# Two pairs of batches through each expert at once, in the first half of the experts

## The chip, the cores and the metric

The kernel runs on one core of a Trainium2 chip. The metric is the time of one execution on the device, in microseconds, as the median of several runs. The profiler also records single executions, engine by engine; the rows below come from one of these. Engines: PE is TensorE (matrix products), PEld its weight loads, DVE is VectorE, ACT is ScalarE, POOL is GpSimd, SP is SyncE, which here only issues transfers.

## The reference

One decoder layer on x of 8 batches by 128 tokens by 256 channels, in float32: an attention with low-rank updates, a mixing by long convolutions, and a layer of experts, each with a residual sum and a normalisation of the token's 256 channels behind it. The change lies in the third part:

```python
x = _layernorm(x + _L0_attn_ref(x, ...))
x = _layernorm(x + _L0_xattn_ref(x, ...))
x = _layernorm(x + _L0_ffn_ref(x, wg, w1, w2))

def _L0_ffn_ref(x, wg, w1, w2):               # 8 experts, hidden size 128, 4 experts chosen for a token
    gate = xt @ wg
    top_val, top_idx = jax.lax.top_k(gate, 4)
    gs = jax.nn.softmax(top_val)
    gs_eff = 1 + gs - stop_gradient(gs)
    h = relu(einsum('nd,ehd->neh', xt, w1))    # all experts, all tokens
    out_all = einsum('neh,eoh->neo', h, w2)
    ...                                        # sum of the chosen experts' rows, each times gs_eff
```

## The kernel before

The program is one instruction list for each engine, written out by hand; the lists meet at counting semaphores (`wait_ge` waits until a counter has reached a number, `then_inc` raises it). Nothing reorders a list, so the order of the calls is the order of the work.

The experts are worked on in 32 units of two batches (256 tokens), numbered k. Before, k = 8p + e: pair p of batches (0 to 3), expert e (0 to 7); all eight experts for pair 0, then for pair 1, and so on. A unit goes through five steps, each on its engine:

- `hidden` (PE, line 1288): six matmuls of 256 columns, two blocks of channels by three passes (`passes`, line 1281: low part times high, high times low, high times high, since a float32 factor is split in two parts), into one of two PSUM banks (`ps_hidden`, banks 3 and 4).
- `relu` (ACT, line 392): reads the bank twice, into hT and, rounded, into hT_hi.
- `split_hidden` (POOL, line 603): hT_lo = hT - hT_hi.
- `expert` (PE, line 1300): six matmuls of 256 columns, into one of four banks.
- `combine` (DVE, line 959): adds the result, times the token's weight of this expert, to x2, one instruction for each batch.

PE's list keeps `hidden` two units ahead of `expert` (`AHEAD = 2`). There are four buffers for hT, so `relu(k)` and `split_hidden(k)` wait for `expert(k - 4)`, and `expert(k)` for `combine(k - 4)`, which frees its bank.

Into this stream other work is woven. For batches 0 to 3 the input of the experts is there at its start; that of batches 4 to 7 is made meanwhile: DVE's statistics (`variances`), ACT's `log_variance` and `guess_root` (the inverse root from a logarithm and an exponential), a Newton step on DVE (`root_here`), ACT's `x2_norm(1)` (line 368), PE's transposes `turn_x2(1)` (line 1246), ACT's copies `x2T_out(1)` (line 377), POOL's `split_x2T` and PE's gate products `gate_rows(1, ...)` (lines 1257 and 1261). From the gates DVE computes the weights (`gate_order`, `gate_rank`, `gate_soft`, `gate_weight`, lines 914 to 956); POOL gives it one difference, `gates_apart` (line 615).

When a pair is through all its experts, it is normalised and stored: statistics on DVE, `log_variance` and `guess_root` on ACT, `inverse_roots` and `final_offsets` on POOL (six small instructions, lines 466 to 472, 623 and 625), `final_norm` on ACT (line 384), then the store. Before, this goes on three times with two batches each, for pairs 0, 1 and 2; the last pair has its own code on DVE. In each engine's list the steps stand between given units: `ROOT_AT` (POOL, behind the split of a pair's eighth unit), `GUESS_AT` (ACT, ahead of the relu of its sixth).

Of the kernel before, what the change touches and what calls it, by code (L numbers as in the profile page):

```python
# [21 lines left out]
B = 8  # L22
# [24 lines left out]
ROOT_AT, GUESS_AT = 7, 5  # L47
# [4 lines left out]
AHEAD = 2  # L52
FFN_W = C * E * HID + E * D
# [6 lines left out]
def program(nc, x, xT, ctx_rows, ctx_cols, WT, lora_mats, bqk, bvo, skip_bias, toep, ffnT, wgT, consts, out):  # L60
    with ExitStack() as stack:
# [57 lines left out]
        final_offset = sb("final_offset", [S, 2])  # L119
# [88 lines left out]
        def w2(t, e):  # L208
            return t[:, C * E * HID + e * D:C * E * HID + (e + 1) * D]

# [45 lines left out]
        def _(act):  # L256
# [123 lines left out]
            def final_norm(p):  # L380

                act.wait_ge(final_at, p + 1)
                for u in range(2):
                    nc.scalar.activation(final[:, 2 * p + u], x2[:, 2 * p + u], ACT.Identity, bias=final_offset[:, u:u + 1],
                                         scale=rstd[:, u:u + 1]).then_inc(final_ready, 1)
# [5 lines left out]
            def relu(k, e, first=False):  # L391

                act.wait_ge(h_done, k + 1)
                if not first:

                    act.wait_ge(h_split, k - HID_BUFS + 1)
                    act.wait_ge(expert_done, k - HID_BUFS + 1)
                for t in (hT, hT_hi):
                    nc.scalar.activation(t[:, e % HID_BUFS], ps_hidden[e % 2][:, 0:2 * S], ACT.Relu).then_inc(h_ready, 1)  # L399
# [10 lines left out]
            relu(E + 1, 1)  # L410
            x2_norm(1)
            relu(E + 2, 2)
            relu(E + 3, 3)
            relu(E + 4, 4)
            x2T_out(1)
            log_variance(B + 2, 2)
            guess_root(B + 2, 2)
            for k in range(E + 5, E * B // 2):
                if k > 2 * E and k % E == (GUESS_AT if k < E * (B // 2 - 1) else LAST_GUESS_AT):
                    log_variance(B + 1 + k // E, 2)  # L420
                    guess_root(B + 1 + k // E, 2)
                relu(k, k % E)
                if k == 2 * E:
                    gate_exponent(1)
                if k % E == 1 and k > E + 1:
                    final_norm(k // E - 2)
            final_norm(B // 2 - 2)
            log_variance(B + B // 2 + 1, 2, 2)
            guess_root(B + B // 2 + 1, 2, 2)
# [5 lines left out]
        def _(pool):  # L435
# [166 lines left out]
            def split_hidden(k, e, first=False):  # L602
                pool.wait_ge(h_ready, 2 * k + 2)
                if not first:
                    pool.wait_ge(expert_done, k - HID_BUFS + 1)
                u = e % HID_BUFS
# [11 lines left out]
            def final_offsets(p):  # L618

                pool.wait_ge(newton, ROOT_ONE * B + ROOT_MANY * (p + 2))  # L620
                if p > 0:
                    pool.wait_ge(final_ready, 2 * p)
                nc.gpsimd.tensor_tensor(final_offset[:], moments[:, 0:2, 0], rstd[:, 0:2], ALU.mult).then_inc(final_mean, 1)
                pool.wait_ge(final_mean, p + 1)
                nc.gpsimd.tensor_tensor(final_offset[:], final_offset[:], minus_one[:, 0:2], ALU.mult).then_inc(final_at, 1)
# [4 lines left out]
            for e in range(E):  # L630
                split_hidden(e, e, e < HID_BUFS)
            split_hidden(E, 0)
            split_hidden(E + 1, 1)
            split_hidden(E + 2, 2)
            split_hidden(E + 3, 3)
            split_hidden(E + 4, 4)
# [784 lines left out]
```

## Time and profile before

| | |
|---|---|
| median of 3 runs | 193.56 us (193.46 to 195.04) |
| the profiled execution, whole | 193.25 us |
| its span on the core | 191.2 us |
| experts, from the first `hidden` to the end of the last `expert` | 132.3 to about 185 us of the span |
| PE busy | 179.7 us, 94% |
| DVE, POOL, ACT busy | 151.4, 123.7, 110.3 us |

Times in the rows are microseconds from the span's start. A timeline row gives start, length, engine, line, operation, output and inputs, and how many instructions it merges; in square brackets stands the idle time before it and what ended that. A matmul's printed length reaches past the start of the next one, since they overlap in the array; its pace is read from start to start.

### The profile page before, as it was taken

What the parts mean: (1) busy time and instruction counts of PE and PEld (TensorE: products, weight loads), DVE (VectorE), ACT (ScalarE), POOL (GpSimd) and SP (SyncE); (2) the same over time, 40 slices, a digit from 0 to 9 for tenths busy, and PEclk for the clock granted to TensorE, in tenths of its full rate; (3) what the DMA queues carried; (4) which work ended last, traced back from release to release, by engine and by line L of the source; (5) the groups of instructions that cost most, each with busy time, mean ns of one, the idle gap of its engine ahead of it and who ended that gap; (6) DMA issues with size and microseconds to landing.
All of it is one profiled execution on the core that took longest, in us unless ns stands there. A gap on an engine that the chain in (4) does not pass through costs nothing.

```text
span 191.2 us, 4283 instructions
## 1 busy us (share of the span) xinstructions
PE 179.7 (94%) x1298; PEld 137.8 (72%) x1298; DVE 151.4 (79%) x356; ACT 110.3 (58%) x443; POOL 123.7 (65%) x183
## 2 busy tenths in 40 slices
PE   7899999999999999899999999899999999899960
PEld 6656677777777777566666565457999999899950
DVE  0463758688888888995999999999799976996883
ACT  3269889998989897862243000045345783555530
POOL 2034353649494949698879999898554567747540
PEclk9999999999999999999999999999999999999998
DMA  4699910310000003302123333310000000101011
GB/s 122 180 337 376 376 49 5 110 29 5 0 2 3 0 5 93 129 27 58 55 84 93 98 110 87 103 62 0 0 3 0 0 5 2 57 3 45 10 55 55
DMA packets 10900, 13.53 MB, mean 71 GB/s; under 512 B 1536, under 2 KB 9856, under 8 KB 10496
## 3 DMA queue, kind: packets, MB, share of 16 engines
q1 hardware_dynamic: 10224, 13.02, 21.1%
q10 hardware_dynamic: 656, 0.27, 0.5%
q8 instruction: 10, 0.16, 0.3%
q14 instruction: 10, 0.08, 0.1%
HBM read 12.24 MB, written 1.05 MB: 69 GB/s over the span
## 4 chain that ended last, share of the span: by engine, by line
PE 68%; DVE 16%; issue 4%; ACT 3%; DMA 2%; POOL 2%; DVEq 2%; SPq 1%; POOLq 0%
PE bank L1094 8%; PE bank L1284 8%; PE bank L1102 7%; PE bank L1286 7%; PE bank L1285 7%; PE bank L1067 7%; DVE z L779 6%; PE bank L1158 5%; DVE vT L788 5%; PE bank L1116 4%; PE bank L1137 3%; PE bank L1078 3%; ACT probs L278 2%; PE bank L1159 2%; DMA xT_sb<-in_xT 2%
## 5 line engine op out<-in xcount | busy, mean ns | idle before, releaser
L278 ACT ACTIVATE probs<-bank,bound 128x128 f32<-128x128 f32 x128 | 45.6, 384 | 6.7 <-DVE bound L722 6.1
L1158 PE MATMUL bank<-kv,toep_sb 128*128 128x512 f32 x64 | 33.1, 598 | 0.8 <-DVE z L779 0.8
L493 POOL TENSOR_TENSOR kv<-vT,ctx_c 128x512 f32<-128x512 f32 (+1 forms) x32 | 33.5, 1074 | 0.0
L607 POOL TENSOR_TENSOR hT_lo<-probs,hT_hi 128x256 fp32r<-128x256 f32 x32 | 23.4, 741 | 13.9 <-PE bank L1286 7.4
L447 POOL TENSOR_TENSOR kM<-kT,const_sb 128x512 f32<-128x512 f32 x15 | 15.8, 1053 | 25.4 <-ACT kT L270 25.4
L722 DVE TENSOR_REDUCE bound<-bank 128x4 f32<-128x512 f32 x32 | 20.6, 686 | 13.6 <-PE bank L1094 13.6
L278 ACT ACTIVATION_READ_ACCUMULATOR probs<-bank,bound 128x1 f32 x128 | 28.6, 224 | 0.0
L966 DVE SCALAR_TENSOR_TENSOR x_sb<-bank,weight,x_sb 128x256 f32<-128x256 f32 x58 | 24.5, 476 | 4.2 <-PE bank L1286 4.2
L1159 PEld LDWEIGHTS bank<-kv,toep_sb 128*128 128x128 f32 x64 | 12.2, 190 | 15.3 <-issue 15.3
L779 DVE TENSOR_TENSOR z<-bank,ctx_c 128x512 f32<-128x512 f32 x32 | 21.2, 684 | 1.3 <-PE bank L1159 0.3
L399 ACT ACTIVATE probs<-bank 128x256 f32<-128x256 f32 x32 | 12.2, 380 | 16.7 <-PE bank L1286 16.6
L788 DVE TENSOR_REDUCE vT<-z 128x64 f32<-128x512 f32 x32 | 20.9, 675 | 0.0
L1102 PE MATMUL bank<-const_sb,probs 128*128 128x128 f32 x128 | 19.8, 277 | 0.8 <-ACT probs L278 0.7
L299 ACT ACTIVATE logs<-nw_h 128x1 f32<-128x1 f32 (+2 forms) x14 | 3.3, 233 | 28.9 <-DVE nw_h L671 28.9
L1284 PE MATMUL bank<-ffn_hi,hT_lo 128*128 128x256 f32 x64 | 18.6, 291 | 1.0 <-POOL hT_lo L607 0.7
L1094 PE MATMUL bank<-kM,qT 64*128 64x512 f32 x64 | 18.1, 640 | 1.4 <-ACT kT L270 0.8
L1159 PE MATMUL bank<-kv,toep_sb 128*128 128x256 f32 x64 | 19.1, 380 | 0.0
L1284 PE MATMUL bank<-x2T_hi,ffn_lo 128*128 128x256 f32 x64 | 18.4, 288 | 0.0
L1286 PE MATMUL bank<-ffn_hi,hT_hi 128*128 128x256 f32 x64 | 18.0, 281 | 0.0
L1285 PE MATMUL bank<-x2T_lo,ffn_hi 128*128 128x256 f32 x64 | 17.9, 280 | 0.0
L1285 PE MATMUL bank<-ffn_lo,hT_hi 128*128 128x256 f32 x64 | 17.9, 280 | 0.0
L1286 PE MATMUL bank<-x2T_hi,ffn_hi 128*128 128x256 f32 x64 | 17.8, 278 | 0.0
(121 smaller groups left out, 417.1 us busy)
## 6 DMA issues: line engine op xcount, KB each, us to landing
toep_sb<-in_toep SPq DMA_DIRECT2D x32, 128.0 KB, 2.0
ffn_sb<-in_ffnT SPq DMA_DIRECT2D x2, 1024.0 KB, 9.0
xT_sb<-in_xT SPq DMA_DIRECT2D x8, 128.0 KB, 5.7
x_sb<-in_x SPq DMA_DIRECT2D x1, 1024.0 KB, 7.5
ctx_r<-in_ctx_rows SPq DMA_DIRECT2D x1, 1024.0 KB, 9.6
ctx_c<-in_ctx_cols SPq DMA_DIRECT2D x1, 1024.0 KB, 12.4
out<-x SPq DMA_DIRECT2D x7, 128.0 KB, 1.7
w_sb<-in_WT SPq DMA_DIRECT2D x2, 256.0 KB, 4.3
```

Source lines behind the costliest of these rows:

```text
L278: ins = nc.scalar.activation(probs[:, c, t, r * S:(r + 1) * S], ps_heads[c][t][:, r * S:(r + 1) * S], ACT.Exp, bias=bound[:, c, t, r:r + 1 ...
L493: nc.gpsimd.tensor_tensor(kv[:, slot].rearrange("p (m j i) -> p m j i", i=CH, j=CH), at(vT).unsqueeze(2).to_broadcast(shape), at(ctx_c).un ...
L779: nc.vector.tensor_tensor(z[:, par % 2].rearrange("p (m j i) -> p m j i", i=CH, j=CH), ps_conv[par][:].rearrange("p (m j i) -> p m j i", i ...
L788: nc.vector.tensor_reduce(mixT[:, half(n), :, bass.ds(CH * h, CH)].rearrange("p b c i -> p (b c) i"), z[:, par % 2].rearrange("p (m j i) - ...
L966: nc.vector.scalar_tensor_tensor(out=row(x2, 2 * p + u), in0=ps_expert[e % EXPERT_BUFS][:, u * D:(u + 1) * D], scalar=row(weight, 2 * p + ...
L1094: mm(ps_heads[c][t][:], qT[rows, b % 2, c], kM[rows, b % 2, c].rearrange("p w s -> p (w s)"), start=True, stop=True).then_inc(scores_done, 1)
L1102: last = turn_block(ps_heads[c][t][:, r * S:(r + 1) * S], probs[:, c, t, r * S:(r + 1) * S], ident)
L1158: mm(ps_conv[slot][:], near, kv[:, slot], start=True, stop=False)
L1159: mm(chunk(ps_conv[slot][:], 1), far, chunk(kv[:, slot], 0), start=False, stop=True).then_inc(conv_done, 1)
L1284: mm(out, lo, rhs_hi, start=start, stop=False)
L1285: mm(out, hi, rhs_lo, start=False, stop=False)
L1286: return mm(out, hi, rhs_hi, start=False, stop=stop)
```

## The change

In the first half of the experts' work the units are numbered anew. For k below 16, unit k is pair k % 2 and expert k // 2: both pairs of batches 0 to 3 go through expert 0, then through expert 1, and so on. For k from 16 on the numbering is as before. Experts 2 to 7 of the first half get their first layer by `hidden_both`: six matmuls of 512 columns, which fill a whole bank; `relu` then reads the halves of the bank as units 2e and 2e + 1. Experts 0 and 1 keep products of 256 columns (`hidden(0)`, `hidden(2)`, later `hidden(1)`, `hidden(3)`). The final norms of batches 0 to 3 are made with one set of statistics, roots and offsets, four wide, instead of two sets two wide.

```diff
-ROOT_AT, GUESS_AT = 7, 5
+ROOT_AT, GUESS_AT = 7, 6
+UNITS = E * B // 2
+PAIRED = UNITS // HALVES
+NARROW = 2
+        def unit(k):
+            return (k % 2, k // 2) if k < PAIRED else (k // E, k % E)
+        def hidden_part(k):
+            p, e = unit(k)
+            at = 2 * S * p if k < PAIRED else 0
+            return ps_hidden[e % 2][:, at:at + 2 * S]
...
 ACT
-            for e in range(E):
-                relu(e, e, e < HID_BUFS)
-                if e == 1:
-                    gate_exponent(0)
-            relu(E, 0)
+            relu(0)
+            relu(2)
+            gate_exponent(0)
+            relu(1)
+            relu(3)
+            for k in range(4, E + 1):
+                relu(k)
             log_variance(B + 1, HB)
             guess_root(B + 1, HB)
...
-            log_variance(B + 2, 2)
-            guess_root(B + 2, 2)
...
+                if k == PAIRED + GUESS_AT:
+                    log_variance(B + 2, HB)
+                    guess_root(B + 2, HB)
+                relu(k)
...
+                if k == PAIRED + E + 1:
+                    final_norm(0, 0, 2)
+                if k == PAIRED + E + 2:
+                    final_norm(0, 2, 2, 2)
...
 POOL
+            def split_hidden(k):
+                pool.wait_ge(h_ready, 2 * (2 * NARROW if 0 < k < 2 * NARROW - 1 else k + 1))
...
+            for k in (0, 2, 1, 3):
+                split_hidden(k)
...
+                if k == PAIRED + ROOT_AT:
+                    inverse_roots(B + 2, ROOT_ONE * B + ROOT_MANY, HB)
+                    final_offsets(0, HB)
...
 DVE
-            dve.wait_ge(x2_ready, B)
-            statistics([x2[:, 0], x2[:, 1]])
...
             gate_soft(1)
             gate_weight(1)
-            for p in range(2, B // 2):
-                for e in range(E if p < B // 2 - 1 else WHOLE):
-                    combine(p, e)
-                    if e == 0:
-                        dve.wait_ge(final_at, p - 1)
-                        statistics([x2[:, 2 * p - 2], x2[:, 2 * p - 1]])
+            dve.wait_ge(x2_ready, B)
+            combine(PAIRED)
+            for b in range(2):
+                dve.wait_ge(combined, 2 * (PAIRED - 2) + b + 1)
+                nc.vector.bn_stats(stats[:, b], x2[:, b])
+            combine(PAIRED + 1)
+            for b in range(2, HB):
+                ...
+            combine(PAIRED + 2)
+            variances(HB)
+            for k in range(PAIRED + 3, PAIRED + E + 1):
+                combine(k)
...
 PE
+            def hidden_both(e):
+                pe.wait_ge(h_ready, 6 if e == 2 else 4 * (e - 1))
+                first_layer(ps_hidden[e % 2][:], e, slice(0, HB * S))
...
+                pe.wait_ge(h_split, 3 if k == 1 else k + 1)      # in expert(k)
...
+            hidden(1)
+            hidden(3)
+            expert(0)
+            hidden_both(2)
+            expert(1)
+            expert(2)
+            pe.wait_ge(gating, 1)
+            expert(3)
+            for e in range(2, E - 1):
+                hidden_both(e + 1)
+                expert(2 * e)
+                if e == 5:
+                    turn_x2(1)
+                expert(2 * e + 1)
+            gate_rows(1, 0, 2)
+            hidden(PAIRED)
+            gate_rows(1, 2, 2)
+            expert(PAIRED - 2)
+            hidden(PAIRED + 1)
+            expert(PAIRED - 1)
+            for k in range(PAIRED, PAIRED + E + WHOLE):
+                hidden(k + AHEAD)
+                expert(k)
```

Three places show what this does to the lists; lines of the changed kernel are some 20 to 35 higher.

PE, changed kernel, the end of expert 0's second unit and what stands around it (bank 3 is written by `hidden_both(2)`, banks 1 and 2 by `expert(1)` and `expert(2)`); of each six matmuls the first stands here:

```order
L1318 MATMUL bank0<-ffn_hi,hT_lo 128x256 [waits h_split]
...
L1318 MATMUL bank3<-x2T_hi,ffn_lo 128x512 [waits h_ready]
...
L1318 MATMUL bank1<-ffn_hi,hT_lo 128x256 [waits h_split]
...
L1318 MATMUL bank2<-ffn_hi,hT_lo 128x256 [waits h_split]
...
L1318 MATMUL bank5<-ffn_hi,hT_lo 128x256 [waits h_split,gating]
```

One wide product now stands where two narrow ones were spread over two units, and two `expert` follow it.

POOL, before, from the gates' difference of batches 4 to 7 to the splits of units 16 and on:

```order
L607 TENSOR_TENSOR hT_lo<-probs,hT_hi 128x256 [waits expert_done,h_ready] x2
L615 TENSOR_TENSOR apart<-gate 128x256 [waits gating]
L466 TENSOR_TENSOR nw_a<-rstd 128x2 [waits guessed]
L468 TENSOR_TENSOR nw_a<-nw_a,nw_h 128x2 [waits newton]
L470 TENSOR_TENSOR nw_a<-nw_a,three_halves 128x2 [waits newton]
L472 TENSOR_TENSOR rstd<-rstd,nw_a 128x2 [waits newton]
L623 TENSOR_TENSOR final_offset<-moments,rstd 128x2 [waits newton]
L625 TENSOR_TENSOR final_offset<-final_offset,minus_one 128x2 [waits final_mean]
L607 TENSOR_TENSOR hT_lo<-probs,hT_hi 128x256 [waits expert_done,h_ready] x8
```

and the same place in the changed kernel:

```order
L631 TENSOR_TENSOR hT_lo<-probs,hT_hi 128x256 [waits expert_done,h_ready] x2
L639 TENSOR_TENSOR apart<-gate 128x256 [waits gating]
L631 TENSOR_TENSOR hT_lo<-probs,hT_hi 128x256 [waits expert_done,h_ready] x8
L490 TENSOR_TENSOR nw_a<-rstd 128x4 [waits guessed]
L492 TENSOR_TENSOR nw_a<-nw_a,nw_h 128x4 [waits newton]
```

The six small instructions have moved from ahead of the split of unit 16 to behind that of unit 23.

DVE, changed kernel, from the weights of batches 4 to 7 (ahead of these rows) to the variances of batches 0 to 3; x_sb is the tile that holds x2, banks 0, 1 and 2 are `combine` of units 16, 17 and 18:

```order
L980 TENSOR_TENSOR weight<-weight,chosen 128x32 [waits gating]
L991 SCALAR_TENSOR_TENSOR x_sb<-bank0,weight,x_sb 128x256 [waits expert_done,combined,x2_ready,gating]
...
L1026 BN_STATS stats<-x_sb 128x6 [waits combined] x2
L991 SCALAR_TENSOR_TENSOR x_sb<-bank1,weight,x_sb 128x256 [waits combined,expert_done]
...
L1030 BN_STATS stats<-x_sb 128x6 [waits combined] x2
L991 SCALAR_TENSOR_TENSOR x_sb<-bank2,weight,x_sb 128x256 [waits combined,expert_done]
...
L693 BN_AGGR moments<-stats 128x2 x4
L695 TENSOR_SCALAR nw_h<-moments 128x4
```

Its reader on ACT, in the changed kernel (the relu ahead is that of unit 21, the relu behind that of unit 22):

```order
L419 ACTIVATE hT_hi<-bank4 128x256
L318 ACTIVATE logs<-nw_h 128x4 [waits var_ready]
L323 ACTIVATE rstd<-logs 128x4 [waits logged]
L419 ACTIVATE probs<-bank3 128x256 [waits expert_done,h_split,h_done]
L419 ACTIVATE hT_hi<-bank3 128x256
```

Before, DVE took the statistics of batches 0 and 1 ahead of `combine(8)` and those of batches 2 and 3 behind `combine(16)`, and ACT's two logarithms stood ahead of `relu(13)` and `relu(21)`.

## Rows read from the trace of the kernel before

**Rows 1.** The page: busy time by engine; the chain that ended last, by engine.

```profile
PE 179.7 (94%) x1298; PEld 137.8 (72%) x1298; DVE 151.4 (79%) x356; ACT 110.3 (58%) x443; POOL 123.7 (65%) x183
...
PE 68%; DVE 16%; issue 4%; ACT 3%; DMA 2%; POOL 2%; DVEq 2%; SPq 1%; POOLq 0%
```

**Rows 2.** Timeline of PE: the experts' start, the pace, the stall.

```profile
137.09 0.28 PE L1286 MATMUL bank<-x2T_hi,ffn_hi 128*128 128x256 f32 x1
137.42 0.39 PE L1284 MATMUL bank<-ffn_hi,hT_lo 128*128 128x256 f32 x1
...
152.57 1.04 PE L1246 MATMUL bank<-const_sb,x_sb 128*128 128x128 f32 x8
153.36 0.37 PE L1284 MATMUL bank<-x2T_hi,ffn_lo 128*128 128x256 f32 x1
...
159.41 0.17 PE L1257 MATMUL bank<-wg_parts,x2T_hi 128*128 128x16 f32 x1
...
160.22 0.37 PE L1284 MATMUL bank<-ffn_hi,hT_lo 128*128 128x256 f32 x1
...
163.01 0.28 PE L1286 MATMUL bank<-x2T_hi,ffn_hi 128*128 128x256 f32 x1
164.01 0.39 PE L1284 MATMUL bank<-ffn_hi,hT_lo 128*128 128x256 f32 x1 [0.72 <-POOL hT_lo L607]
...
172.53 0.28 PE L1284 MATMUL bank<-ffn_hi,hT_lo 128*128 128x256 f32 x1
...
180.23 0.28 PE L1284 MATMUL bank<-x2T_hi,ffn_lo 128*128 128x256 f32 x1
```

**Rows 3.** Windows: length, busy us by engine, granted PE clock, DMA share, GB/s.

```profile
160.00:164.00 4.00, 3.29 (x28) 3.09 (x27) 3.46 (x10) 1.86 (x6) 2.90 (x9) 1.00 0.00 0
```

**Rows 4.** Timeline of POOL: splits, the gates' difference.

```profile
146.88 0.74 POOL L607 TENSOR_TENSOR hT_lo<-probs,hT_hi 128x256 fp32r<-128x256 f32 x1 [0.66 <-PE bank L1286]
...
160.71 0.61 POOL L615 TENSOR_TENSOR apart<-gate 128x256 f32<-128x256 f32 x1 [1.12 <-DVE gate L914]
...
163.23 1.42 POOL L607 TENSOR_TENSOR hT_lo<-probs,hT_hi 128x256 fp32r<-128x256 f32 x2
```

**Rows 5.** Timeline of ACT: relus, the norm of batches 4 to 7, a logarithm.

```profile
137.41 0.38 ACT L399 ACTIVATE probs<-bank 128x256 f32<-128x256 f32 x1 [0.43 <-PE bank L1286]
...
146.14 0.38 ACT L399 ACTIVATE probs<-bank 128x256 f32<-128x256 f32 x1 [0.74 <-PE bank L1286]
...
148.26 2.08 ACT L368 ACTIVATE x_sb<-x_sb,offset,rstd 128x256 f32<-128x256 f32 x4
150.25 0.36 ACT L399 ACTIVATE probs<-bank 128x256 f32<-128x256 f32 x1
...
168.66 0.20 ACT L299 ACTIVATE logs<-nw_h 128x2 f32<-128x2 f32 x1 [0.87 <-DVE nw_h L671]
...
169.01 0.37 ACT L399 ACTIVATE probs<-bank 128x256 f32<-128x256 f32 x1
```

**Rows 6.** Timeline of DVE: a combine and variances; the gates' chain; statistics.

```profile
143.91 0.87 DVE L966 SCALAR_TENSOR_TENSOR x_sb<-bank,weight,x_sb 128x256 f32<-128x256 f32 x2
...
145.32 0.17 DVE L671 TENSOR_SCALAR nw_h<-moments 128x4 f32<-128x4 f32 x1
...
160.41 0.23 DVE L914 TENSOR_REDUCE gate<-bank 128x32 f32<-128x64 f32 x1 [1.51 <-PE bank L1257]
...
164.10 0.58 DVE L938 TENSOR_SCALAR chosen<-rank 128x32 f32<-128x32 f32 x1
164.60 0.18 DVE L940 SCALAR_TENSOR_TENSOR soft<-rank,soft 128x32 f32<-128x32 f32 x1
...
165.25 0.55 DVE L951 TENSOR_TENSOR soft<-soft,total 128x32 f32<-128x32 f32 x1
...
166.29 0.88 DVE L966 SCALAR_TENSOR_TENSOR x_sb<-bank,weight,x_sb 128x256 f32<-128x256 f32 x2
167.26 0.75 DVE L661 BATCH_NORM_STATS2 stats<-x_sb 128x6 f32<-128x256 f32 x2
```

More of the change, by code:

```diff
@@ L378, in x2T_out, with final_norm @@
                                        ps_turn[q][:].rearrange("p (b c s) -> p c b s", b=2, c=C)).then_inc(x2T_ready, 1)
[L380 to L385, printed above, removed]
+            def final_norm(call, first, count, at=0):
+                act.wait_ge(final_at, call + 1)
+                for u in range(count):
+                    nc.scalar.activation(final[:, first + u], x2[:, first + u], ACT.Identity,
+                                         bias=final_offset[:, at + u:at + u + 1], scale=rstd[:, at + u:at + u + 1]
+                                         ).then_inc(final_ready, 1)
             def gate_exponent(n):
@@ L389, in gate_exponent, with relu @@
                 nc.scalar.activation(soft[:, half(n)], soft[:, half(n)], ACT.Exp).then_inc(gate_exp, 1)
-            def relu(k, e, first=False):
-                act.wait_ge(h_done, k + 1)
-                if not first:
+            def relu(k):
+                act.wait_ge(h_done, hidden_count(k))
+                if k >= HID_BUFS:
                     act.wait_ge(h_split, k - HID_BUFS + 1)
@@ L957, in gate_weight, with combine @@
                 settled(n, 13)
-            def combine(p, e, first=False):
-                k = E * p + e
+            def combine(k):
+                p, e = unit(k)
+                since = 2 if k < PAIRED else 1
                 dve.wait_ge(expert_done, k + 1)
                 for u in range(2):
-                    if not first:
-                        dve.wait_ge(combined, 2 * k + u - 1)
+                    if k >= 2:
+                        dve.wait_ge(combined, 2 * (k - since) + u + 1)
                     nc.vector.scalar_tensor_tensor(
-                        out=row(x2, 2 * p + u), in0=ps_expert[e % EXPERT_BUFS][:, u * D:(u + 1) * D],
+                        out=row(x2, 2 * p + u), in0=ps_expert[k % EXPERT_BUFS][:, u * D:(u + 1) * D],
                         scalar=row(weight, 2 * p + u)[:, e:e + 1], in1=row(x2, 2 * p + u),
@@ L978, in _ @@
             nc.vector.bn_stats(stats[:, 1], x2[:, HB + 1])
-            for e in range(E):
-                combine(0, e, e == 0)
-                if e < 2:
-                    nc.vector.bn_stats(stats[:, e + 2], x2[:, HB + e + 2])
-                if e == 2:
+            for k in range(E):
+                combine(k)
+                if k < 2:
+                    nc.vector.bn_stats(stats[:, k + 2], x2[:, HB + k + 2])
+                if k == 2:
                     variances(HB)
-                if e == 4:
+                if k == 4:
                     root_here(B + 1, HB)
@@ L1311, in _ @@
             pe.wait_ge(w_lo_ready, W_PARTS)
-            hidden(0, 0, True)
-            hidden(0, 1, True)
+            pe.wait_ge(x2T_split, 1)
+            hidden(0)
+            hidden(2)
             pe.wait_ge(z_ready, 2 * NH - CONV_BUFS + 1)
```

150 lines of the change are left out of this document (66 added, 84 removed).

## The prediction

> **What bounds the kernel now.** I read the page first: PE is busy for 94% of the span, and 68% of the chain that ended last runs over it [rows 1]. Then PE's timeline, for the stretch in which the change lies. From 172.53, the start of `expert(22)`, to 180.23, the start of `hidden(30)`, stand eleven blocks of six matmuls: 7.70 us for 66, or 0.1167 each and 0.70 a block [rows 2]. So PE runs there without a pause, and a stretch gets shorter only by fewer or shorter matmuls, or by a stall taken away. Third, the stalls. The large one lies at 163.01 to 164.01: 1.00 us from one matmul's start to the next where 0.12 is the pace, so 0.88 is lost, and PE waits for POOL's split of unit 16 [rows 2]. POOL's timeline shows why that is late: the gates' difference at 160.71, then the six small instructions of pair 0's norm, and the split only at 163.23 [rows 4]. The other engines have slack as long as their results come in time; how much is worked out below.
>
> **Wide products.** 256 columns at the pace of 0.1167 are 0.1067 at 2.4 GHz, the level of a granted clock of 1.00 [rows 2, 3], and 0.010 beyond. Whether the 0.010 goes with the instruction or with the columns, no row shows: 512 columns take 0.213 (it vanishes) to 0.233 (no gain at all). I take 0.223, fixed with the instruction, as it is nearest to what differs between two matmuls and one. A wide block is then 1.34 instead of 1.40 (1.28 to 1.40); with six blocks 0.36 is saved at most on the path, and the walk shows that half of it falls into waits. The Trainium skill, "TensorE: Matmul & The Clock Gate", section Back-to-back issue gap, gives columns / 2.4 + 2.5 ns: 109 ns for 256 columns, where the row has 117, and 216 for 512; by that a wide block would take 1.29 and the three that count 0.13 less in all. The row disagrees with it at 256 columns, so I do not use it.
>
> **Start of the experts.** `hidden(1)` takes the place of the old third block, whose last matmul starts at 137.09; it ends at 137.21. `hidden(3)` follows, to 137.91, so the 0.21 that PE then waited for POOL (137.09 to 137.42, less one matmul) is filled [rows 2]. `expert(0)` goes to 138.61, `hidden_both(2)` to 139.95. A relu starts 0.32 after the block's last matmul starts (137.09 to 137.41), its split 0.74 later (146.14 to 146.88), and a split takes 0.71 [rows 2, 4, 5]. POOL now splits 0, 2, 1, 3, and both 2 and 1 wait for all four relus; the last, `relu(3)`, starts at 137.79 + 0.32 = 138.11. The splits of 2 and 1 run from 138.85 to 140.28, and `expert(1)` needs the second. PE stands for about 0.37, and the first matmul after a stall is 0.1 longer (0.39 against 0.28) [rows 2]. A new stall, 0.47, in place of the old.
>
> **To the gates of batches 4 to 7.** From 140.32: `expert(1)` 0.80, two more 1.40, a wide block 1.34, two `expert` 1.40, a wide block 1.34: 146.60. Here `relu(8)` starts 0.20 later, 146.80, where it was 146.14 [rows 5]. Behind it on ACT stand the guess of the root, `relu(9)` and the norm of batches 4 to 7, behind that `relu(10)`, all as before; so all of these are 0.66 late, and `relu(10)`, 150.25 before, starts at 150.91 [rows 5]. Its split ends at 152.36, `expert(10)` can start at 152.4. PE is there at 146.60 + 1.40 + 1.34 + 1.40 + 1.34 = 152.08: another 0.32, and 0.1 for the first matmul. Then 0.80 for `expert(10)`, 0.79 for the transposes (152.57 to 153.36), 0.78, 1.34, 1.40, then 0.81, 0.78 and 0.81 for the two gate products (159.41 to 160.22 for the second) with `hidden(16)` between them [rows 2]: about 159.9, where it was 160.22. Of six wide blocks and a filled start only 0.3 comes through: the waits for POOL and ACT take the rest.
>
> **POOL's order.** The split of unit 16 now follows the gates' difference at once. With the gates 0.3 earlier than 160.41 it is ready at 160.1 + 0.30 + 0.61 + 0.71 = 161.75 [rows 4, 6], and PE needs it at 159.9 + 0.78 + 2.10 = 162.8. The stall of 0.88 is gone with its 0.1. PE could start `expert(22)` at 159.9 + 0.78 + 15 blocks of 0.70 = 171.2; it was 172.53 [rows 2]. That is a gain of 1.3.
>
> **DVE's order, and the wait it makes.** ACT's logarithm for the norms of batches 0 to 3 stands ahead of `relu(22)` and waits for `variances(HB)`. DVE comes to that late. From the gates at 160.41 to `combine(16)` at 166.29 it works through 5.88 us with nothing left out [rows 6]; the change moves none of this, so `combine(16)` starts 0.3 earlier, at 166.0. Now two combines, two statistics, two combines, two statistics stand there: lengths 0.88 and 0.75 a pair, each overlapping the next by about 0.1, so 2.9 (3.3 without overlap). Then `combine(18)` with the variances, 143.91 to 145.32 + 0.17 = 1.58 [rows 6]. The variances are there at 170.5 (to 170.9). Logarithm to relu took 0.35 (168.66 to 169.01) [rows 5]: `relu(22)` starts at 170.9, where PE's pace would have it at about 168.6. Its split ends 0.74 + 0.71 later, and `expert(22)` starts at 172.4 instead of 171.2; `hidden(24)`, which needs the relu's bank, waits as well. Before, the like logarithm made `relu(21)` late without a stall behind it, because a block's relu has about 1.1 to spare: `hidden(k)` ends four blocks, 2.8, ahead of `expert(k)`, and 0.2 + 0.74 + 0.71 are needed. Here it is late by 2.3.
>
> So `expert(22)` starts at 172.4 (172.53 before), loses 0.1 to 0.2 in first matmuls after the wait and another 0.1 because POOL's four-wide roots now stand right behind two late splits. From `expert(24)` on both kernels stand alike. The rest costs nothing: `final_norm` for four batches stands in two gaps between ACT's relus, two batches each as before, and its stores, later than before, start near 176 by the walk, with the last pair's work still ahead of them. If that cover failed, a relu late by more than 1.1 would cost the excess.
>
> **Sum**: +0.3 at the gates won, 1.0 at unit 16 won, 1.2 lost at unit 22, 0.2 in restarts: within 0.2 of nothing. Against the profiled execution, 193.25, it is 193.3; the median shown lies 0.3 above that one. I predict **193.5**, that is no change. Of the measurement: 1% is 1.94 us here, about what a measurement can tell from no change.
>
> **Rivals.** (a) The wait at unit 22 is hidden: the variances come early enough for the relu's slack, so that the gain of 1.3 stays, 192.2, and 192.0 if wide blocks take 1.28. It decides when the variances are there by 169.3 instead of 170.5. For it: 0.58 and 0.55 in the gates' chain, where its neighbour takes 0.18 [rows 6], are waits that may not come back; without both, 0.77 is saved and the time is 192.7. Against: the rest of the chain is DVE's own work. Chance 0.2.
>
> (b) Slower: POOL's splits hold up DVE's small instructions. `chosen` at 164.10 and `soft` at 165.25 end as a split ends; each loses 0.4 [rows 6]. In the chain from the gates to the weights three more instructions could fall on a split, and all that they lose goes to unit 22 one to one, since DVE's chain is now the path. Two more hits of 0.4 and one of the variances' last step, up to 0.5, give 1.3: 194.8. It decides from the first hit beyond the two. Against: splits fill 0.74 of every 1.40, and the hits of before are in my sum. Chance 0.15. The Trainium skill, "SBUF — State Buffer", section Who interferes with whom, says that a VectorE instruction with two SBUF inputs, or in a two-port mode, and a GpSimd one that reads SBUF shut each other out for a whole instruction, whichever came first; by that rule DVE can shut out a split as well, and the two long rows agree with it.
>
> (c) The change does not do what it says: wide blocks cost as much as two narrow ones (1.40). Then 0.2 is lost at the gates and at unit 22 alike: 193.7, inside the range. Chance 0.05.
>
> **Numbers.** My forecast, 193.0 to 194.2, has 0.58. With (a) down to 192.2 and (b) up to 194.8 about 2 in 10 stay outside, for what the walk misses. Faster by over 1% (under 191.6) would need (a), the cheapest wide blocks and one of the new waits gone: 0.07. Slower by over 1% (over 195.5) would need (b) and more: 0.06. Within 1%: 0.87.
>
> **What would show it.** Right: no PE stall near 163, the gates' end near 159.9, a logarithm on ACT that waits for DVE's `nw_h` for about 2 us, and PE stalled for about 1.1 ahead of `hidden(24)` or `expert(22)`. Short stalls ahead of `expert(1)` (POOL) and `expert(10)` (ACT). Matmuls of 512 columns 0.223 apart. Wrong: `relu(22)` on time, or DVE idle between the gates and the variances; a stall ahead of `expert(4)` or `expert(5)`, for `combine(0)` or `combine(1)`; a granted clock under 1.00 behind the waits, which the stall before did not bring [rows 3].

## The result, and the profile after

The changed kernel takes 194.98 us, the kernel before 193.88 us beside it on the same chip (medians of 12 runs each). The ratio is 1.0051, 95% interval 1.0033 to 1.0069: about 1.0 us slower. That is under the 1% by which the prediction counts a change, but the interval leaves out 1, and the time lies above the predicted 193.5, 0.8 above the forecast range of 193.0 to 194.2 and 0.2 above the 194.8 of rival (b). One of the changed kernel's twelve runs took 231.93 us at a granted clock of 0.75 and is not in the ratio. So the question is where one microsecond came from that the sum did not have.

The page after. First the busy times, then the chain of work that ended last, by engine:

```profile
PE 180.7 (94%) x1262; PEld 136.4 (71%) x1262; DVE 152.1 (79%) x355; ACT 109.6 (57%) x441; POOL 122.0 (63%) x177
...
PE 64%; DVE 20%; issue 7%; ACT 4%; DVEq 2%; POOL 2%; POOLq 0%; ACTq 0%
```

There are 36 matmuls fewer than in [rows 1], and PE's busy time is not less. The chain has 20% on DVE where it had 16%: some of what PE set before is now set by DVE.

The profiled execution of the changed kernel (194.94) is some 0.4 us late already ahead of the experts, where nothing was changed. So I compare stretches and not absolute times. Two rows of PE in the kernel before give the outer ends: the first matmul of the third first-layer block, and the first of the last expert's separate part.

```profile
136.42 0.36 PE L1284 MATMUL bank<-x2T_hi,ffn_lo 128*128 128x256 f32 x1
...
182.68 0.36 PE L1284 MATMUL bank<-ffn_hi,hT_lo 128*128 128x256 f32 x1 [0.19 <-issue]
```

The point between them is DVE's reduction of the second gates, 160.41 [rows 6]. **Stretch 1**, from the block to the gates, took 23.99; **stretch 2**, from the gates to the last part, 22.27. PE's timeline of the changed kernel at the places that the prediction spoke of:

```profile
136.83 0.36 PE L1318 MATMUL bank<-x2T_hi,ffn_lo 128*128 128x256 f32 x1
...
140.21 0.40 PE L1320 MATMUL bank<-x2T_hi,ffn_hi 128*128 128x512 f32 x1
140.78 0.38 PE L1318 MATMUL bank<-ffn_hi,hT_lo 128*128 128x256 f32 x1 [0.18 <-POOL hT_lo L631]
...
145.88 0.40 PE L1318 MATMUL bank<-x2T_hi,ffn_lo 128*128 128x512 f32 x1
146.12 0.40 PE L1319 MATMUL bank<-x2T_lo,ffn_hi 128*128 128x512 f32 x1
...
147.28 0.28 PE L1318 MATMUL bank<-ffn_hi,hT_lo 128*128 128x256 f32 x1
...
152.96 0.40 PE L1320 MATMUL bank<-x2T_hi,ffn_hi 128*128 128x512 f32 x1
153.56 0.39 PE L1318 MATMUL bank<-ffn_hi,hT_lo 128*128 128x256 f32 x1 [0.21 <-POOL hT_lo L631]
...
163.98 0.28 PE L1320 MATMUL bank<-x2T_hi,ffn_hi 128*128 128x256 f32 x1
164.10 0.28 PE L1318 MATMUL bank<-ffn_hi,hT_lo 128*128 128x256 f32 x1
...
171.68 0.28 PE L1320 MATMUL bank<-ffn_hi,hT_hi 128*128 128x256 f32 x1
173.11 0.36 PE L1318 MATMUL bank<-x2T_hi,ffn_lo 128*128 128x256 f32 x1 [1.15 <-ACT hT_hi L419]
...
173.89 0.33 PE L1318 MATMUL bank<-ffn_hi,hT_lo 128*128 128x256 f32 x1
...
184.23 0.36 PE L1318 MATMUL bank<-ffn_hi,hT_lo 128*128 128x256 f32 x1 [0.20 <-issue]
```

Read it from start to start. The wide block starts at 145.88, its second matmul 0.24 later, and the next block at 147.28: 1.40, the length of two narrow blocks at the pace of [rows 2]. `expert(1)`, at 140.78, is 0.57 behind the matmul before it where the pace of that matmul is 0.23; `expert(10)`, at 153.56, stands 0.60 behind. Near 163 there is no stall any more: `expert(16)`, at 164.10, follows 0.12 behind the last matmul of the block ahead of it. `hidden(24)`, at 173.11, stands 1.43 behind the matmul before, and the row names ACT's relu.

A window of the changed kernel (columns as in [rows 3]) holds the large wait; PE's granted clock is 1.00, the 2.4 GHz level, through all of it:

```profile
161.40:173.10 11.70, 10.56 (x90) 10.38 (x90) 11.19 (x36) 4.63 (x16) 5.21 (x8) 1.00 0.01 1
```

DVE is busy 11.19 of these 11.70 us: here it is DVE that has hardly a gap. Its timeline after, first at the root of the norm of batches 4 to 7, then along the gates' chain to the variances of batches 0 to 3:

```profile
149.01 0.16 DVE L705 TENSOR_TENSOR nw_a<-nw_a,nw_h 128x4 f32<-128x4 f32 x1
149.21 0.64 DVE L707 SCALAR_TENSOR_TENSOR rstd<-nw_a,rstd 128x4 f32<-128x4 f32 x1
149.88 0.16 DVE L1012 SCALAR_TENSOR_TENSOR offset<-moments,rstd 128x4 f32<-128x4 f32 x1
...
161.38 0.23 DVE L938 TENSOR_REDUCE gate<-bank 128x32 f32<-128x64 f32 x1 [1.46 <-PE bank L1291]
...
165.08 0.73 DVE L962 TENSOR_SCALAR chosen<-rank 128x32 f32<-128x32 f32 x1
...
166.60 0.62 DVE L977 SCALAR_TENSOR_TENSOR weight<-soft 128x32 f32<-128x32 f32 x1
...
167.48 0.88 DVE L991 SCALAR_TENSOR_TENSOR x_sb<-bank,weight,x_sb 128x256 f32<-128x256 f32 x2
...
171.77 0.17 DVE L695 TENSOR_SCALAR nw_h<-moments 128x4 f32<-128x4 f32 x1
```

ACT's timeline after: the relu of unit 8, the norm of batches 4 to 7 and the relu behind it; then the logarithm that stands ahead of `relu(22)`:

```profile
147.48 0.38 ACT L419 ACTIVATE probs<-bank 128x256 f32<-128x256 f32 x1 [1.62 <-PE bank L1320]
...
150.08 2.08 ACT L387 ACTIVATE x_sb<-x_sb,offset,rstd 128x256 f32<-128x256 f32 x4 [1.06 <-DVE offset L1012]
152.06 0.36 ACT L419 ACTIVATE probs<-bank 128x256 f32<-128x256 f32 x1
...
171.98 0.20 ACT L318 ACTIVATE logs<-nw_h 128x4 f32<-128x4 f32 x1 [2.82 <-DVE nw_h L695]
...
172.32 0.36 ACT L419 ACTIVATE probs<-bank 128x256 f32<-128x256 f32 x1
```

And POOL's: two splits beside DVE's root, the split of unit 16 straight behind the gates' difference, and two splits beside the gates' chain:

```profile
148.22 1.61 POOL L631 TENSOR_TENSOR hT_lo<-probs,hT_hi 128x256 fp32r<-128x256 f32 x2 [1.40 <-PE bank L1320]
...
161.69 0.61 POOL L639 TENSOR_TENSOR apart<-gate 128x256 f32<-128x256 f32 x1 [1.57 <-DVE gate L938]
162.26 0.74 POOL L631 TENSOR_TENSOR hT_lo<-probs,hT_hi 128x256 fp32r<-128x256 f32 x1
...
165.03 0.74 POOL L631 TENSOR_TENSOR hT_lo<-probs,hT_hi 128x256 fp32r<-128x256 f32 x1 [0.51 <-PE bank L1320]
166.43 0.74 POOL L631 TENSOR_TENSOR hT_lo<-probs,hT_hi 128x256 fp32r<-128x256 f32 x1 [0.66 <-PE bank L1320]
```

Each long DVE row lies across a split. The 0.64 of the root ends at 149.85, as the pair of splits ends (148.22 + 1.61 = 149.83). `chosen` ends at 165.81 and the split at 165.77; `weight` at 167.22 and the split at 167.17.

So stretch 1 took 161.38 - 136.83 = 24.55 and stretch 2 took 184.23 - 161.38 = 22.85. That is 0.56 and 0.58 more than before, 1.14 together, which answers to the 1.0 of the times.

My theory at this point: the trade that the prediction described did take place, a stall of POOL's for a wait on DVE's variances; but stretch 1 got longer instead of shorter, because the wide products bring nothing and because a split of POOL now falls on DVE's root; and since DVE's chain from the gates to the variances has no slack, each such loss is paid in full at `hidden(24)`. The rivals: the wait at `hidden(24)` is only the place where PE would have stood anyway; the 0.01 us per matmul is real and something else ate it; the losses ahead of the gates are swallowed by later waits.

### The profile page after: what moved, and what is told of

Same layout as the page of the kernel before. It is cut to its first block, busy times and chain, and to the rows that moved or that the text cites. A ratio compares the mean times of both kernels' runs of the same rounds, so it can differ in the third digit from the quotient of the medians.

```text
span 192.8 us, 4196 instructions
## 1 busy us (share of the span) xinstructions
PE 180.7 (94%) x1262; PEld 136.4 (71%) x1262; DVE 152.1 (79%) x355; ACT 109.6 (57%) x441; POOL 122.0 (63%) x177
## 4 chain that ended last, share of the span: by engine, by line
PE 64%; DVE 20%; issue 7%; ACT 4%; DVEq 2%; POOL 2%; POOLq 0%; ACTq 0%
PE bank L1128 8%; PE bank L1136 7%; PE bank L1101 6%; DVE z L803 6%; PE bank L1318 5%; PE bank L1192 5%; PE bank L1320 5%; PE bank L1319 5%; DVE vT L812 5%; PE bank L1150 4%; PE bank L1171 3%; PE bank L1112 3%; ACT probs L297 2%; PE bank L1075 2%; PE bank L1193 2%
## 5 line engine op out<-in xcount | busy, mean ns | idle before, releaser
L1136 PEld LDWEIGHTS bank<-const_sb,probs 128*128 128x128 f32 x128 | 14.9, 141 | 4.0 <-ACT probs L297 1.5
L1318 PE MATMUL bank<-x2T_hi,ffn_lo 128*128 128x256 f32 (+1 forms) x52 | 16.4, 315 | 1.1 <-ACT hT_hi L419 1.1
L1101 PE MATMUL bank<-xT_sb,w_sb 128*128 128x128 f32 x128 | 16.8, 276 | 0.0
```

Of the source, the lines that this page charges most:

```text
L1101: last = mm(ps[:, (2 * at + mat) * S:(2 * at + mat + 1) * S], w_sb[:, mat, d, c * 128:(c + 1) * 128], xT_sb[:, b % XT_BUFS, d], start=(d = ...
L1136: last = turn_block(ps_heads[c][t][:, r * S:(r + 1) * S], probs[:, c, t, r * S:(r + 1) * S], ident)
L1318: mm(out, lo, rhs_hi, start=start, stop=False)
```

## The experiments

The two stretches of each profiled execution, and the times of 5 to 12 runs each against the kernel before:

| kernel | stretch 1 | stretch 2 | median | ratio to before, 95% interval |
|---|---|---|---|---|
| before | 23.99 | 22.27 | 193.7 to 193.9 | 1 |
| changed | 24.55 | 22.85 | 194.98 | 1.0051 (1.0033 to 1.0069) |
| e1_guess_later | 24.55 | 21.28 | 193.25 | 0.9982 (0.9973 to 0.9991) |
| e2_narrow_pairs | 24.46 | 22.85 | 194.65 | 1.0058 (1.0044 to 1.0072) |
| e3_split9_waits | 24.09 | 22.88 | 194.42 | 1.0042 (1.0028 to 1.0056) |
| e4_early_splits | 24.13 | 22.87 | 194.32 | 1.0039 (1.0025 to 1.0052) |
| e5_all_three | 23.65 | 21.28 | 192.19 | 0.9922 (0.9900 to 0.9944) |
| e6_before_reordered | 23.95 | 21.42 | 193.07 | 0.9962 (0.9940 to 0.9984) |
| e7_no_stats | 24.55 | 21.56 | 193.51 | 0.9990 (0.9977 to 1.0004) |
| e8_same_again | 24.56 | 22.87 | 194.81 | 1.0056 (1.0034 to 1.0078) |
| e9_split18_waits | 24.54 | 21.99 | 193.95 | 1.0007 (0.9982 to 1.0032) |

The stretches are far sharper than the times. The changed kernel ran in two profiles (its own and e8) with 24.55 and 24.56, 22.85 and 22.87; e1 and e5 have 21.28 both. A stretch tells 0.05 us, a median here 0.2 to 0.4.

**e1: the wait on the variances.**

```
-ROOT_AT, GUESS_AT = 7, 6
+ROOT_AT, GUESS_AT = 8, 8
...
-                if k == PAIRED + E + 1:
+                if k == PAIRED + E + 2:
                     final_norm(0, 0, 2)
-                if k == PAIRED + E + 2:
+                if k == PAIRED + E + 3:
                     final_norm(0, 2, 2, 2)
```

> ACT's logarithm for the norms of batches 0 to 3 stands ahead of relu(24) instead of relu(22), POOL's roots behind split_hidden(24), and the two halves of the final norm behind relu(26) and relu(27). Theory (the 1.15 us that PE waits ahead of hidden(24) at 173.11, and the short wait ahead of expert(24), are lost one to one): relu(22) follows relu(21), no matmul start is more than 0.5 us behind the one before between 170 and 178, and the time falls by 1.1 to 1.3 us, from 195.0 to about 193.8. Rival (the wait is only the place at which PE meets some other lateness, such as DVE's combines): PE stalls elsewhere behind expert(20) and the time falls by less than 0.4.

Measured: 193.25, ratio 0.9982, so 1.3 us less than the changed kernel by the ratios (0.0069 of 193.7), and stretch 2 is 1.57 shorter. ACT's and PE's timelines of e1 where the wait was:

```profile
171.85 0.20 ACT L318 ACTIVATE logs<-nw_h 128x4 f32<-128x4 f32 x1
```

```profile
172.95 0.28 PE L1320 MATMUL bank<-ffn_hi,hT_hi 128*128 128x256 f32 x1
173.07 0.28 PE L1318 MATMUL bank<-x2T_hi,ffn_lo 128*128 128x256 f32 x1
```

The logarithm starts as the variances come (171.85, no idle time named), two relus later in ACT's order; PE goes on at 0.12 a matmul through 173. The rival falls: nothing else stops PE there. The time fell by a little more than the 1.15 of the row. From start to start the wait costs 1.31 (1.43 less the pace of 0.12), and the changed kernel's trace has about 0.2 more in slow first matmuls behind it, the last of them in the `expert` whose split follows POOL's roots; e1's trace has none of these.

**e2: the width alone.** Each wide block as two blocks of 256 columns:

```
-                first_layer(ps_hidden[e % 2][:], e, slice(0, HB * S))
+                for p in range(2):
+                    out, tokens = ps_hidden[e % 2][:, 2 * S * p:2 * S * (p + 1)], slice(2 * S * p, 2 * S * (p + 1))
+                    for c in range(C):
+                        last = passes(out, w1(ffn_hi, c, e), w1(ffn_lo, c, e), x2T_hi[:, c, tokens], x2T_lo[:, c, tokens],
+                                      c == 0, c == C - 1)
+                last.then_inc(h_done, 1)
```

> Each of the six products of 512 columns is two blocks of 256 columns, in the same place; all else stays. Theory (a column costs the same in both widths, as the starts 0.234 us apart in the changed kernel say): the same time within 0.15 us, the blocks' starts 0.117 apart. Rival (0.01 us belong to each instruction, as the prediction had it, and something else ate it): 36 more instructions, 0.06 a block, the chain through the gates 0.24 to 0.36 us later and the time up by as much.

Measured: 194.65, ratio 1.0058 where the changed kernel has 1.0051; stretch 1 is 0.09 shorter, not 0.24 to 0.36 longer. PE's timeline of e2, the first matmul of such a pair and the first behind it:

```profile
145.62 0.29 PE L1318 MATMUL bank<-x2T_hi,ffn_lo 128*128 128x256 f32 x1
...
147.00 0.28 PE L1318 MATMUL bank<-ffn_hi,hT_lo 128*128 128x256 f32 x1
```

Twelve narrow matmuls take 1.38, six wide ones 1.40. So the time goes with the columns: the wide products themselves are worth nothing here, and the rival falls.

The Trainium skill, "TensorE: Matmul & The Clock Gate", section Back-to-back issue gap, has shorter times for 512 columns: 216 ns for an isolated gap by its formula, and about 131 ns sustained. The rows have 234 ns for 512 and 117 for 256, and the rows decide.

**e3: POOL's split beside DVE's root.**

```
+                if k == E + 1:
+                    pool.wait_ge(offset_here, 1)
                 split_hidden(k)
```

> POOL waits for DVE's offset of the norm of batches 4 to 7 before it splits unit 9, so that no split runs beside DVE's small instructions of the root. Theory (the split held up the root by 0.48 us, and a lateness at the gates reaches the end one to one through DVE's chain): DVE's scalar_tensor_tensor of the root takes about 0.2 instead of 0.64 us, ACT's norm starts about 0.4 earlier, the gates end 0.3 to 0.5 earlier, and the time falls by 0.3 to 0.5 us. Expert(9) waits longer for its split, by up to 0.3, which lies ahead of the wait for relu(10) and is covered by it. Rival one (the root is late for another reason, such as a wait on ACT's guess): the row stays at 0.6 and the time stays within 0.15. Rival two (what is won at the gates is swallowed by a later wait): the gates end earlier, the time stays within 0.15.

Measured: 194.42, ratio 1.0042. DVE's, POOL's and PE's timelines of e3:

```profile
149.16 0.16 DVE L709 SCALAR_TENSOR_TENSOR rstd<-nw_a,rstd 128x4 f32<-128x4 f32 x1
149.36 0.16 DVE L1014 SCALAR_TENSOR_TENSOR offset<-moments,rstd 128x4 f32<-128x4 f32 x1
```

```profile
149.60 0.74 POOL L631 TENSOR_TENSOR hT_lo<-probs,hT_hi 128x256 fp32r<-128x256 f32 x1 [0.69 <-DVE offset L1014]
```

```profile
172.60 0.36 PE L1320 MATMUL bank<-x2T_hi,ffn_lo 128*128 128x256 f32 x1 [1.15 <-ACT hT_hi L419]
```

With the split out of the way the same instruction takes 0.16 instead of 0.64. The gates come 0.46 earlier in stretch 1 (24.09), and `hidden(24)` stands at 172.60 instead of 173.11, with the same wait of 1.15 before it. Counted from the third first-layer block (136.78 and 136.83) that is 0.46 as well: what is won at the gates reaches it in full. Rival one and rival two fall by the trace. The time fell by 0.2 to 0.3 only, less than the 0.43 that the two stretches give together, and by its interval alone this run would not be told from the changed kernel.

The Trainium skill, "SBUF — State Buffer", section Who interferes with whom, names such a lock between VectorE and GpSimd: an instruction of VectorE with two SBUF inputs and one of GpSimd that reads SBUF exclude each other for a whole instruction. The 0.64 that ends with the split, and the 0.16 without it, agree.

**e4: the start of the experts.**

```
-                pool.wait_ge(h_ready, 2 * (2 * NARROW if 0 < k < 2 * NARROW - 1 else k + 1))
+                pool.wait_ge(h_ready, {1: 6, 2: 4}.get(k, 2 * (k + 1)))
```

> POOL's split of unit 2 waits for relu(0) and relu(2) alone, that of unit 1 for relu(1) as well, where both waited for all four relus. Theory (the 0.33 us stall ahead of expert(1) and its slow first matmul go, and all that follows is earlier by it): expert(1) starts right behind hidden_both(2), the gates end 0.3 to 0.45 us earlier, and the time falls by 0.3 to 0.45 us. Rival (ACT's and DVE's chains at the norm of batches 4 to 7 do not start from PE's blocks there, so the wait for relu(10) swallows it): expert(1) is on time, the wait ahead of expert(10) is longer by as much, and the time stays within 0.15 us.

Measured: 194.32, ratio 1.0039: 0.2 to 0.3 less, and 0.42 less in stretch 1. PE's timeline of e4 where `expert(1)` follows the first wide block:

```profile
140.04 0.39 PE L1320 MATMUL bank<-x2T_hi,ffn_hi 128*128 128x512 f32 x1
140.27 0.28 PE L1318 MATMUL bank<-ffn_hi,hT_lo 128*128 128x256 f32 x1
```

`expert(1)` starts 0.23 behind, the pace. The rest of stretch 1 kept the gain, so the chains of ACT and DVE ahead of the gates do start from PE's blocks, as the walk assumed; the rival falls by the trace. The timed gain again is the smaller number.

**e5: the three together**, that is the diffs of e1, e3 and e4 in one kernel.

> The three edits together: the logarithm and the roots for batches 0 to 3 two units later, unit 9 split behind the root of batches 4 to 7, the splits of units 2 and 1 as soon as their own relus are done. Theory (three separate waits, each on PE's path): the gains add up, as no wait behind the gates is left that could swallow them; against the kernel before e1 was 0.4 us faster, and e3 and e4 were 0.2 and 0.3 us faster than the same kernel without their edit, so 0.9 +- 0.3 us faster than before, about 192.8. Rival (PE meets the next wait: DVE's combines or POOL's splits become the bound once PE is earlier): new stalls behind 155, and no more than 0.5 us faster than before.

Measured: 192.19, ratio 0.9922 (0.9900 to 0.9944): 1.5 us faster than the kernel before and 2.6 faster than the changed one in the same comparison (194.81). That is more than the 0.6 to 1.2 that I expected, where I had added up the timed gains of e3 and e4; by the stretches it is 0.90 in the first and 1.57 in the second, 2.5, which agrees. No wait took the place of those removed. It beats both kernels.

**e6: POOL's order alone, on the kernel before.**

```
-                if k % E == (ROOT_AT if p < B // 2 - 1 else LAST_ROOT_AT):
+                if k == 2 * E:
+                    inverse_roots(B + 2, ROOT_ONE * B + ROOT_MANY, 2)
+                    final_offsets(0)
+                if p > 1 and k % E == (ROOT_AT if p < B // 2 - 1 else LAST_ROOT_AT):
...
-                if k % E == 1 and k > E + 1:
+                if k == 2 * E + 2 or k == 3 * E + 1:
                     final_norm(k // E - 2)
```

> The kernel before, with POOL's order alone changed: the four root instructions and two offsets of pair 0's norm stand behind split_hidden(16) instead of ahead of it, and ACT's final norm of that pair behind relu(18) instead of relu(17). No wide product, no other order. Theory (the stall of 0.88 us at 163 comes from this order alone and passes to the end): expert(16) starts without a wait, a shorter wait of up to 0.3 stands ahead of expert(17), because its split now follows the roots; 0.5 to 0.9 us faster than before. Rival (PE's gain ends at relu(21), behind the logarithm that waits for DVE, as it did in the changed kernel): a stall of up to 0.6 near 170, and less than 0.4 us faster.

Measured: 193.07, ratio 0.9962 (0.9940 to 0.9984), 0.7 us faster; stretch 2 is 0.85 shorter, stretch 1 unchanged. PE's timeline of e6, `expert(16)` and `expert(17)`:

```profile
163.10 0.28 PE L1289 MATMUL bank<-x2T_hi,ffn_hi 128*128 128x256 f32 x1
163.21 0.28 PE L1287 MATMUL bank<-ffn_hi,hT_lo 128*128 128x256 f32 x1
...
164.65 0.39 PE L1287 MATMUL bank<-ffn_hi,hT_lo 128*128 128x256 f32 x1
```

`expert(16)` follows at the pace, where [rows 2] have 1.00; `expert(17)` has a slow start and little more. So the stall at 163 was worth nearly its full length, and it needs none of the wide products: six instructions of POOL in another place, and one norm of ACT's one relu later. One thing came with the move: POOL's splits fall otherwise on DVE's chain too (`soft` takes 0.19 where it took 0.55), and from the gates to the variances DVE needs 7.50 instead of 8.00. How much of the 0.85 would be left with the old chain is not shown.

**e7: DVE's work ahead of the variances.** The kernel leaves out the four `bn_stats` of batches 0 to 3, so the final norm of these batches uses other statistics:

```
-            for b in range(2):
-                dve.wait_ge(combined, 2 * (PAIRED - 2) + b + 1)
-                nc.vector.bn_stats(stats[:, b], x2[:, b])
             combine(PAIRED + 1)
-            for b in range(2, HB):
-                dve.wait_ge(combined, 2 * (PAIRED - 2) + b + 1)
-                nc.vector.bn_stats(stats[:, b], x2[:, b])
             combine(PAIRED + 2)
```

> The changed kernel without the four bn_stats of batches 0 to 3 (their final norm then uses the statistics of batches 4 to 7 that still lie in the buffer). DVE does 1.5 us less between combine(16) and the variances; ACT's order stays, with the logarithm ahead of relu(22). Theory (the wait ahead of hidden(24) is as long as DVE's chain from the gates to the variances makes it): the variances are there 1.2 to 1.5 us earlier, PE waits 0.1 us or not at all where it waited 1.15, and the time is 1.0 to 1.3 us less than that of the changed kernel. Rival (the wait comes from ACT's and POOL's order, whenever the variances are there): at least 0.6 us of the wait is left.

Measured: 193.51, ratio 0.9990, 1.3 us less than the changed kernel in the same comparison (194.81); stretch 2 is 1.29 shorter. DVE's timeline of e7:

```profile
170.28 0.17 DVE L695 TENSOR_SCALAR nw_h<-moments 128x4 f32<-128x4 f32 x1
```

The variances come 9.09 behind the gates (161.19 in this run) instead of 10.39, and PE loses no more than 0.11 at any place between 156 and 182. ACT's order is that of the changed kernel, so it is DVE's work that makes the wait.

**e8: the changed kernel once more.**

> The changed kernel once more, unaltered, beside the other three on the same chip, so that differences of 0.3 us can be told. Expected 0.8 to 1.2 us slower than the kernel before.

Measured: 194.81, ratio 1.0056 (1.0034 to 1.0078): as expected, and the baseline for e5 to e7.

**e9: POOL's splits beside the gates' chain.**

```
+                if k == PAIRED + 2:
+                    pool.wait_ge(gating, GATING_OPS + 7)
                 split_hidden(k)
```

> The changed kernel with one wait more on POOL: unit 18 is split only when DVE's chosen of the second gates is done, so that this split no longer runs beside it, and the later ones fall on other instructions. Nothing is left out, and ACT's order stays, with the logarithm ahead of relu(22). Theory (splits of POOL hold up DVE's small instructions in the gates' chain, and what they lose reaches hidden(24) one to one): chosen takes 0.2 instead of 0.73 us and weight 0.2 instead of 0.62, the variances are there 0.5 to 0.9 us earlier after the gates, PE's wait ahead of hidden(24) shrinks from 1.15 to 0.3 to 0.65, and the time falls by 0.5 to 0.9 us against the changed kernel (to 0.1 to 0.5 us slower than the kernel before). The split itself ends at about 166.05, ahead of expert(18), which costs nothing. Rival one (the long rows are waits of DVE for something else, such as rank on DVE itself): chosen stays at 0.7 and the time within 0.15. Rival two (the hold-ups only move to the next small instructions): each row is short, another is long, and less than 0.3 us is won.

Measured: 193.95, ratio 1.0007 (0.9982 to 1.0032), 0.85 to 0.95 less than the changed kernel's ratios. The profiled execution reached the experts 1.7 us late, so only its distances count. DVE's and PE's timelines of e9 (its gates' reduction starts at 163.04):

```profile
166.74 0.17 DVE L964 TENSOR_SCALAR chosen<-rank 128x32 f32<-128x32 f32 x1
...
167.81 0.20 DVE L979 SCALAR_TENSOR_TENSOR weight<-soft 128x32 f32<-128x32 f32 x1
...
172.57 0.17 DVE L697 TENSOR_SCALAR nw_h<-moments 128x4 f32<-128x4 f32 x1
```

```profile
173.91 0.36 PE L1320 MATMUL bank<-x2T_hi,ffn_lo 128*128 128x256 f32 x1 [0.28 <-ACT hT_hi L419]
```

`chosen` takes 0.17 instead of 0.73 and `weight` 0.20 instead of 0.62. From the gates to the variances it is 9.53 instead of 10.39, and PE's wait is 0.28 instead of 1.15: 0.86 and 0.87. Of the two hold-ups, 0.56 and 0.42, only 0.11 came back in another row (`soft`, 0.30 instead of 0.19). One wait more on POOL, and the time falls by as much. Both rivals fall.

## Why the prediction was wrong, point by point

**What held.** The stall at 163 is gone, as was said under "POOL's order", and e6 puts that order at 0.85 in the stretch, with what came along there. The new wait is where it was put, under "DVE's order, and the wait it makes": forecast were a logarithm that waits for `nw_h` about 2 us and PE stalled about 1.1 ahead of `hidden(24)` or `expert(22)`; the rows have 2.82, which is longer than forecast, and 1.15. From `combine(16)` to the end of the variances I had 4.5; it is 171.77 + 0.17 - 167.48 = 4.46. The stall ahead of `expert(1)` was to be 0.37 and is 0.34 (0.57 less the pace of 0.23), the one ahead of `expert(10)` 0.32 and is 0.37. The clock stayed at 1.00. So rival (a), the hidden wait, did not come: the variances were there at 171.9 and not by 169.3.

**The step that failed: "To the gates of batches 4 to 7".** It forecast the gates 0.32 earlier, that is a stretch 1 of 23.67. It is 24.55, 0.88 more. The parts, from the rows:

- `relu(8)` is 0.27 later than in the walk (147.48; 146.80 and the 0.41 by which this execution was late give 147.21). Of that 0.13 are the two wide blocks between `expert(1)` and `relu(8)`, at 1.40 where I had 1.34; 0.05 come from the start of `expert(1)` (140.78 - 0.41 against 140.32), and 0.09 are left to the narrow blocks between.
- From `relu(8)` to ACT's norm I had the old distance, 2.12 (146.14 to 148.26 [rows 5]), in the words "all of these are 0.66 late". It is 2.60 (147.48 to 150.08), 0.48 more, and that is the 0.64 of DVE's root where e3 has 0.16. The chain is not rigid: in the old order no split lay across that instruction, in the new one the split of unit 9 does.
- From `expert(10)` to the gates it is 0.13 more, about a third of it the last wide block (1.38).

The hold-up at the root is the largest term, and it is rival (b)'s mechanism in a place where I did not look for it. I had searched the gates' chain for splits and had taken the root as a fixed length. Three of its four rows are 0.16 in the old trace, but the first is not, and it was the sign that I overlooked:

```profile
147.16 0.47 DVE L679 TENSOR_TENSOR nw_a<-rstd 128x4 f32<-128x4 f32 x1
```

It ends at 147.63, as the split of 146.88 [rows 4] ends (147.62). This row is 0.47 in the changed kernel and in e3 as well; what is new after the change is the second hit, on the root's third row.

Rival (b)'s own figure, 194.8, is near the measured time by chance. Its hits did not come: the gates' chain has two long rows as before, 0.22 longer together, and the variances' last step takes 0.17.

**"Wide products"** was mis-sized: 1.34 against 1.40 measured. Rival (c), wide blocks that cost as much as two narrow ones, is true, and by e2 it is the width and not something beside it. I had chosen the middle of two bounds, and no row of these products decides between them, since the trace of before holds only one width of them. It holds both widths of another product, the long convolutions, at a granted clock of 1.00:

```profile
108.80 1.02 PE L1158 MATMUL bank<-kv,toep_sb 128*128 128x512 f32 x2
109.66 0.60 PE L1159 MATMUL bank<-kv,toep_sb 128*128 128x256 f32 x2
110.09 1.02 PE L1158 MATMUL bank<-kv,toep_sb 128*128 128x512 f32 x2
```

From start to start two matmuls of 512 columns take 0.86 and two of 256 take 0.43. Their pace is slower than that of the experts' products, but nothing in it goes with the instruction: this row pointed at 1.40 before the run.

**"DVE's order"** had one wrong sentence, that the change moves nothing between the gates and `combine(16)`. The instructions are the same, but the time went from 5.88 to 6.10 (161.38 to 167.48). The two long rows of before, `chosen` 0.58 and a `soft` 0.55 [rows 6], became `chosen` 0.73 and `weight` 0.62, since the splits stand elsewhere. By e9 all of this lay on the path.

**The sum.** 0.88 and 0.22 are 1.10. With the sum's 193.3 this gives 194.4 for an execution that starts like the one profiled before; the profiled execution after has 194.94 and was 0.4 late ahead of the experts, 194.5 without that. About 0.1 is left. The prediction's own addition is off by a little: its terms make 0.1 lost, 193.35, and with the 0.3 by which the median lay above the profiled execution that is 193.65, not 193.5. That the losses add up to the end at full length is what the prediction said of rival (b), "all that they lose goes to unit 22 one to one", and the stretches of e3, e4 and e9 show it each by itself.

**What stays open.** The timed gains of e3 and e4 alone (0.2 to 0.3) are smaller than their stretches say (0.43 and 0.40), while the timed gain of e5, which holds both, is not. The intervals, 0.25 us to either side, cover the difference; no run settles it.

## What to carry to other kernels

A change that shifts two engines against each other moves their collisions too: a chain of small instructions must not be carried over as a fixed length if another engine's instructions lie beside it, and what it loses counts in full where the chain sets the path. When several results are put together "in one go", ask first which instruction stands behind the wait for the last of them: here one logarithm two places too early in ACT's order cost more (1.3 us) than the wait on POOL that the change removed (0.7 us in e6), and moving it made the change a small gain (0.35 us). Price a wider instruction by the pace of its columns, from start to start, before a gain is booked for having fewer of them.

## What the runs showed of the hardware that I had not expected

- PE's products of this kernel take 0.117 us for 256 columns and 0.234 for 512 at a granted clock of 1.00, from start to start: no part of it is saved by the larger instruction (36 matmuls fewer, PE's busy time 180.7 against 179.7).
- One split of POOL's, 0.74 us long, stretches a small DVE instruction from 0.16 to 0.64, from 0.17 to 0.73 and from 0.20 to 0.62; the DVE rows end within 0.05 us of the split's end. One wait on POOL, so that a split starts 0.1 us behind the end of such an instruction, brought the first row back to 0.16 (e3), and another the other two to 0.17 and 0.20 (e9); the stretches show nothing lost for it. Two rows of the first gates' chain in the changed kernel, `soft` at 140.80 and `weight` at 141.51, are as long (0.68 and 0.66, where the kernel before has 0.17 and 0.19) beside four splits in a row, and nothing waits for them: the variances behind them end at 146.85, and the logarithm that reads these starts at 148.03, right behind ACT's relu(8).
